# Pair slots from bfloat16 tables in two parts, and an earlier place for the second layer's expert weights

## The diff under test

Each entry of the tables becomes bfloat16. A pair's number is split into the pair tile (0 to 49) and the row in it plus one (1 to 128), which bfloat16 holds exactly; `to_pair` holds both side by side, and the sum 128 times the first plus the second is taken after the product. `to_row` is built in five parts of 10 pair tiles, and TensorE may start on each part. The count of tiles by expert moves ahead of the tables.

In the second layer, experts 8 to 15 of w2 are issued behind w1 at the start of the mean, with the router's weights, its bias and b1 ahead of them; experts 0 to 7 are issued when the last product of the neighbour sums is done. b2 is issued when the slots are ready. The wait for w2 moves to the first second product. The memory is laid out anew for this: the ring of gathered rows and its tables lie where w2's experts 0 to 7 come later.

```diff
         if layer == 0:
...
         else:
-            q.wait_ge(x_graph, 3 * NT)
...
+            q.wait_ge(n_sums_psum, NI)
+            w2_next_sync(q, range(0, W2_HALF))
...
         q.wait_ge(slots_ready, layer + 1)
         q.wait_ge(mask_ready, layer + 1)
-        for e in range(n_exp):
-            q.dma_start(m.w2[:, e, :, :], w2[e].rearrange("(c p) d -> p c d", p=P)).then_inc(w2_landed, 16)
+        if layer == 0:
+            for e in range(n_exp):
+                q.dma_start(m.w2[:, e, :, :], w2[e].rearrange("(c p) d -> p c d", p=P)).then_inc(w2_landed, 16)
+        else:
+            q.dma_start(m.b2_flat, b2.rearrange("e d -> (e d)").partition_broadcast(P)).then_inc(bias_landed, 16)
+
+    def router_next_sync(q):
+        m = spaces[1]
+        _, b1, _, _, router = (dr[n] for n in MOE[1])
+        q.dma_start(m.wr, router.rearrange("(k p) e -> p k e", p=P)).then_inc(router_landed, 16)
+        q.dma_start(m.bias_r, dr["L1_ffn_gate_b"].partition_broadcast(P)).then_inc(router_landed, 16)
+        with nc.allow_non_contiguous_dma(reason="the first biases, one column per 128 units"):
+            for e in range(EX[1]):
+                q.dma_start(m.b1[:, e, :], b1[e].rearrange("(c p) -> p c", p=P)).then_inc(router_landed, 16)
+
+    def w2_next_sync(q, experts):
+        for e in experts:
+            q.dma_start(spaces[1].w2[:, e, :, :],
+                        dr["L1_ffn_w2"][e].rearrange("(c p) d -> p c d", p=P)).then_inc(w2_landed, 16)
...
         p.wait_ge(tile_row_landed, 32 * (layer + 1))
-        p.wait_ge(w2_landed, 16 * (EX[0] + layer * EX[1]))
         turn_tensor(p, layer, 0)
...
         if step == 4:
-            p.wait_ge(pairs_ready, layer + 1)
             for q in range(2 * NT):
-                o = p.matmul(bank[4][:, 0:NTILES[layer]], m.to_row[:, q, :], m.to_tile[:, q, :], start=(q == 0),
+                if q % PAIR_PART == 0:
+                    p.wait_ge(pairs_ready, (layer * 2 * NT + q) // PAIR_PART + 1)
+                o = p.matmul(bank[4][:, 0:2 * NTILES[layer]], m.to_row[:, q, :], m.to_pair[:, q, :], start=(q == 0),
                              stop=(q == 2 * NT - 1))
             o.then_inc(tokens_psum, 1)
...
     def second_tensor(p, layer, q):
...
+        if q == 0:
+            p.wait_ge(w2_landed, 16 * (EX[0] + layer * EX[1]))
...
         if step == 2:
             for q in range(len(b.chunks)):
                 bucket_positions(v, b, q, m.pos)
+            bucket_tiles(v, b.end, b.n, ntiles, m.compare, m.tiles_f, m.tiles_i).then_inc(tiles_ready, 1)
...
         if step == 4:
             vo.wait()
-            vo(v.tensor_tensor(m.to_row, spread(iota, 1, 2 * NT), spread(m.at_row, 2, P), ALU.is_equal))
             vo(v.tensor_tensor(m.to_tile, spread(iota[:, 0:ntiles], 1, 2 * NT), spread(m.at_tile, 2, ntiles),
                                ALU.is_equal))
-            for k in range(2):
-                vo(v.tensor_scalar(m.token[:, k, :], iota[:, 0:NT], float(P), pair_base[:, k:k + 1], ALU.mult, ALU.add))
-            vo.wait()
-            v.tensor_tensor(m.to_tile, m.to_tile, spread(m.token.rearrange("p k j -> p (k j)"), 2, ntiles),
-                            ALU.mult).then_inc(pairs_ready, 1)
+            vo.wait()
+            vo(v.tensor_tensor(m.to_pair[:, :, 0:ntiles], m.to_tile, spread(iota[:, 0:2 * NT], 2, ntiles), ALU.mult))
+            vo(v.tensor_scalar(m.to_pair[:, :, ntiles:2 * ntiles], m.to_tile, row_count, None, ALU.mult))
+            vo.wait()
+            for a in range(0, 2 * NT, PAIR_PART):
+                v.tensor_tensor(m.to_row[:, a:a + PAIR_PART, :], spread(iota, 1, PAIR_PART),
+                                spread(m.at_row[:, a:a + PAIR_PART], 2, P), ALU.is_equal).then_inc(pairs_ready, 1)
         if step == 5:
             v.wait_ge(tokens_psum, layer + 1)
...
             vo(v.tensor_copy(place, bank[4][:, 0:ntiles]))
             vo.wait()
+            vo(v.scalar_tensor_tensor(place, place, float(P), bank[4][:, ntiles:2 * ntiles], ALU.mult, ALU.add))
+            vo.wait()
...
         if step == 6:
-            bucket_tiles(v, b.end, b.n, ntiles, m.compare, m.tiles_f, m.tiles_i).then_inc(tiles_ready, 1)
...
         for e in range(EX[1]):
             q.dma_start(w1_next[:, e, :, :],
                         dr["L1_ffn_w1"][e].rearrange("(k p) f -> p k f", p=P)).then_inc(next_landed, 16)
+        router_next_sync(q)
+        w2_next_sync(q, range(W2_HALF, EX[1]))
```

More of the change, by code:

```diff
@@ L120, in build @@
     HOOK = 2
+    PAIR_PART = 10
     SUM_BANKS = (6, 7, 3, 1)
@@ L150, in build @@
     valid_row = sbuf("valid_row", [P, 1])
-    pair_base = sbuf("pair_base", [P, 2])
+    row_count = sbuf("row_count", [P, 1])
     stats = sbuf("ln_stats", [P, NT, 6])
@@ L322, in items_vector @@
         v.tensor_scalar(valid_row, iota_item[:, 0:1], float(LAST), None, ALU.is_lt).then_inc(vec_set, 1)
-        for k in range(2):
-            vo(v.tensor_scalar(pair_base[:, k:k + 1], iota_item[:, 0:1], 1.0 + k * NT * P, None, ALU.add))
+        vo(v.tensor_scalar(row_count, iota_item[:, 0:1], 1.0, None, ALU.add))
         v.wait_ge(firsts_landed, 16)
@@ L1305, in expert_space @@
         arena.used = base
[L1306 to L1311, removed]
         if layer == 0:
-            arena.used = now_at
+            m.w1 = arena.take(n_exp, K, F)
+            w2_at = arena.used
+            m.w2 = arena.take(n_exp, FC, D)
+            now_at = arena.used
             m.w1s, m.w2s = arena.take(K, F), arena.take(FC, D)
+            after_now, arena.used = arena.used, now_at
+            m.w1_now = arena.take(2, K, F)
+            assert arena.used <= after_now
             m.b1s = arena.take(FC)
[L1316 to L1319, removed]
+            m.b1 = arena.take(n_exp, FC)
+            m.b2s = arena.take(D)
+            m.wr = arena.take(K, n_exp)
+        else:
+            m.w1 = w1
+            m.wr, m.bias_r, m.b1 = beside_mean
+            arena.used = w2_next_at
+            m.w2 = arena.take(n_exp, FC, D)
+            arena.used = base
         m.pair_w = arena.take(2, NT)
@@ L1324, in expert_space @@
         m.slot_f = arena.take(2, MT)
+        route_at = w2_at if layer == 0 else arena.used
+        if layer == 1:
+            m.w1_now = arena.take(2, K, F)
+        m.b2 = arena.take(n_exp, D)
         work_at = arena.used
         m.rows = arena.take(4, D)
-        m.rows_T = arena.take(2, K, 2 * P)
+        m.rows_T = arena.take(2, K, 2 * P if layer == 0 else P)
         m.hid_s = arena.take(FC, 2 * P) if layer == 0 else None
-        arena.used = w2_at
+        arena.used = route_at
         m.logits = arena.take(NT, n_exp)
         m.hit = arena.take(2, NT, n_exp)
-        m.probs = arena.take(NT, n_exp)
+        m.probs = arena.take(NT, n_exp) if layer == 0 else None
         m.tmp = arena.take(NT, n_exp)
-        m.one = arena.take(4, NT)
         member = arena.take(2 * NT, n_exp, dtype=BF16)
@@ L1338, in expert_space @@
         work = arena.take(2, 512)
+        ranked, arena.used = arena.used, route_at
+        m.to_row = arena.take(2 * NT, P, dtype=BF16)
+        arena.used = max(arena.used, ranked)
+        m.one = arena.take(4, NT)
         small = arena.take(4, n_exp)
@@ L1342, in expert_space @@
         m.pos = arena.take(2 * NT)
-        m.bias_r = arena.take(n_exp)
         m.pos_i = arena.take(2 * NT, dtype=I32)
         m.at_tile, m.at_row = arena.take(2 * NT), arena.take(2 * NT)
[L1346 to L1349, removed]
+        m.to_tile = arena.take(2 * NT, ntiles, dtype=BF16)
+        m.to_pair = arena.take(2 * NT, 2 * ntiles, dtype=BF16)
+        route_end = arena.used
         m.member = member
@@ L1363, in expert_space @@
         m.b1_flat = m.b1.rearrange("p e c -> p (e c)")
-        arena.used = base
+        assert arena.used <= (arena.words if layer == 0 else w2_next_at)
+        assert route_end <= (now_at if layer == 0 else arena.used)
+        arena.used = base if layer == 0 else w2_next_at
         m.picked = arena.take(PICKS, 2, D)
@@ L1371, in build @@
     w1_next = arena.take(EX[1], K, FF[1])
+    beside_mean = arena.take(K, EX[1]), arena.take(EX[1]), arena.take(EX[1], FF[1] // P)
     after_w1 = arena.used
     sums = arena.take(NT, D + 2)
[L1374 to L1380, removed]
     wT = arena.take(2, K, D)
@@ L1386, in build @@
     r_cnt = arena.take(NT)
+    w2_next_at = arena.words - EX[1] * (FF[1] // P) * D
+    W2_HALF = EX[1] // 2
+    assert arena.used <= w2_next_at
+    arena.used = w2_next_at
+    g_ring = arena.take(16, D + 2)
+    wa = arena.take(2, K, D)
+    g_hot = arena.take(2 * G, P)
+    s_dst_i = arena.take(NI, dtype=I32)
+    s_dst_f = arena.take(NI)
+    s_dst = arena.take(NI, dtype=U32)
+    s_loc = arena.take(NI)
     sorted_value = s_dst_f
+    assert arena.used <= arena.words - (EX[1] - W2_HALF) * (FF[1] // P) * D
     spaces = [expert_space(0, 0, None), expert_space(1, after_w1, w1_next)]
@@ L1464, in build @@
     PAIRS = [list(range(a, min(NT, a + 2))) for a in range(0, NT, 2)]
```

(28 more changed lines are left out.)

## What the kernel has to compute

```python
def reference(x, src, dst, ...):
    x = x + L0_gnn(layernorm(x), src, dst, ...)            # two attention layers over the edges
    x = x + L0_ffn(layernorm(x), ...)                      # shared expert + top 2 of 8, F = 1024, gelu
    x = x + L1_gnn(layernorm(x), ..., edge_index)          # the mean over neighbours, below
    x = x + L1_ffn(layernorm(x), ...)                      # top 2 of 16, F = 512, below
    return x

def L1_gnn(x, W1, b1, W2, b2, edge_index):
    dst, nbr = edge_index
    agg = segment_sum(x[nbr], dst)
    cnt = segment_sum(1, dst)
    mean = agg / maximum(cnt, 1.0)
    return x @ W1.T + b1 + mean @ W2.T + b2

def L1_ffn(x, gate_w, gate_b, w1, b1, w2, b2, gamma, beta):
    topk_vals, topk_idx = top_k(x @ gate_w + gate_b, 2)
    topk_w = softmax(topk_vals)
    h = relu(einsum('bsh,ehf->bsef', x, w1) + b1)
    expert_out = einsum('bsef,efh->bseh', h, w2) + b2
    moe = sum(topk_w * take_along_axis(expert_out, topk_idx))
    return layernorm(x + moe) * gamma + beta
```

## Where the time went without the edit

| | us |
|---|---|
| median of 3 runs | 3081.66 (3077.65 to 3081.97) |
| profiled execution, its own time | 3085.65 |
| span of its profile | 3083.9 |
| busy in it: PE (TensorE) | 2164.9 (70%) |
| POOL (GpSimd) | 2011.7 (65%) |
| DVE (VectorE) | 1739.8 (56%) |
| ACT (ScalarE) | 1100.4 (36%) |

### Profiler output for the unedited kernel

The page is one execution under the profiler, slowest core; times in us unless marked ns, Lnnn a source line. Parts: engine busy times, 40 slices in busy tenths (PEclk is TensorE's granted clock), DMA queues, the critical chain, the costliest instruction groups (busy, mean ns, idle before and its releaser), DMA issues.

```text
span 3083.9 us, 39842 instructions
## 1 busy us (share of the span) xinstructions
PE 2164.9 (70%) x10662; PEld 1737.9 (56%) x10662; DVE 1739.8 (56%) x4149; ACT 1100.4 (36%) x2938; POOL 2011.7 (65%) x1998
## 2 busy tenths in 40 slices
PE   4477777765777778459999999716565557449990
PEld 3255555544555555348889999714343335449990
DVE  7678987884777777932322222355554444614337
ACT  1576556644566666222233333320000001103333
POOL 1777767714777777777777777447777773018655
PEclk9678877777777777659999999959987877559995
DMA  5445455524455555160311111273333333242225
GB/s 131 127 130 131 126 120 135 133 71 125 129 132 136 134 135 134 27 194 1 96 38 39 39 38 37 69 236 107 103 103 103 103 104 55 70 123 71 73 63 167
DMA packets 211596, 315.03 MB, mean 102 GB/s; under 512 B 65826, under 2 KB 157045, under 8 KB 211093
## 3 DMA queue, kind: packets, MB, share of 16 engines
q0 software_dynamic: 84048, 198.89, 24.0%
q1 hardware_dynamic: 126342, 113.20, 12.4%
q10 hardware_dynamic: 990, 0.41, 0.1%
HBM read 276.44 MB, written 36.29 MB: 101 GB/s over the span
## 4 chain that ended last, share of the span: by engine, by line
PE 26%; POOL 19%; issue 6%; DMA 4%; DVE 3%; SPq 1%; ACT 0%; DVEq 0%; POOLq 0%
PE bank L1703 10%; PE bank L1792 10%; POOL arena L2067 9%; POOL sorted_places L1287 8%; PE bank L2125 3%; DMA arena<-norm_table,arena 2%; PE bank L1780 1%; PE bank L2092 1%; POOL arena L673 1%; PE bank L1724 1%; DMA arena<-pair_rows 1%; SPq L1505 1%; PE bank L1678 0%; DVE x_nodes L2298 0%; SPq L1486 0%
## 5 line engine op out<-in xcount | busy, mean ns | idle before, releaser
L673 POOL DMA_INDIRECT arena<-table,arena x830 | 811.6, 978 | 347.9 <-issue 234.4
L811 PE MATMUL bank<-arena 128*128 128x264 f32 x1660 | 613.3, 517 | 180.7 <-DVE arena L1009 105.4
L811 PEld LDWEIGHTS bank<-arena 128*128 128x128 f32 x1660 | 383.8, 250 | 293.2 <-issue 84.0
L1287 POOL DMA_INDIRECT sorted_places<-edge_value,edge_place x391 | 433.7, 1109 | 119.1 <-issue 119.1
L2067 POOL DMA_INDIRECT arena<-norm_table,arena x415 | 404.0, 973 | 138.2 <-issue 119.5
L2125 PE MATMUL bank<-arena 128*128 128x258 f32 x830 | 271.2, 483 | 180.7 <-DMA arena<-norm_table,arena 178.6
L1619 ACT ACTIVATE arena<-bank,arena 128x128 f32<-128x128 f32 x704 | 201.5, 369 | 389.5 <-PE bank L1703 389.5
L1703 PE MATMUL bank<-arena 128*128 128x128 f32 x2816 | 336.7, 276 | 0.2 <-DVE arena L1997 0.2
L2125 PEld LDWEIGHTS bank<-arena 128*128 128x128 f32 x830 | 187.8, 237 | 257.3 <-DMA arena<-norm_table,arena 222.2
L1009 DVE TENSOR_TENSOR arena<-arena,bank 128x264 f32 x830 | 313.2, 422 | 28.3 <-PE bank L811 23.5
L2220 DVE TENSOR_TENSOR arena<-arena,bank 128x258 f32 x415 | 175.8, 424 | 270.2 <-PE bank L2125 237.2
(11 more groups left out here) (314 smaller groups left out, 3170.6 us busy)
## 6 DMA issues: line engine op xcount, KB each, us to landing
arena<-local_rows SPq DMA_DIRECT2D x206, 128.0 KB, 3.1
arena<-in_L_ffn_w SPq DMA_DIRECT2D x32, 512.0 KB, 8.7
arena<-table,arena POOLq DMA_INDIRECT x830, 3.2
arena<-pair_rows SPq DMA_DIRECT2D x48, 256.0 KB, 4.4
arena<-in_L_ffn_W1p SPq DMA_DIRECT2D x8, 1024.0 KB, 16.3
arena<-in_L_ffn_W2p SPq DMA_DIRECT2D x8, 1024.0 KB, 12.5
arena<-norm_table,arena POOLq DMA_INDIRECT x415
table<-arena SPq DMA_DIRECT2D x48, 132.0 KB, 1.9
```

The costliest lines, as they stand in the source:

```text
L673: g_.indirect_dma_start(out=ring[:, c % (RING * G), :], out_offset=None, in_=tables[layer], in_offset=bass.IndirectOffsetOnAxis(ap=item_sr ...
L811: p.matmul(bank[SUM_BANKS[i % 4]][:, 0:ROW], sum_hot[:, (g % 3) * G + k, :], ring[:, i % (RING * G), :], start=True, stop=True).then_inc(s ...
L1287: g.indirect_dma_start(out=sorted_places, out_offset=bass.IndirectOffsetOnAxis(ap=edge_at[0:n, c:c + 1], axis=0), in_=edge_value[0:n, c:c ...
```

## A guess before measuring

The prediction took a chain of single steps between neighbour mean and first expert tile to set the second expert layer's time. Gains of 51 and some 3 us, less about 1 and 3, gave about 50: 3031 us, range 3021 to 3045.

## Timing with the edit

The edit saved 1.8% of the run time.

| | before | after |
|---|---|---|
| median, us | 3081.81 (3077.65 to 3083.3) | 3027.53 (3021.86 to 3030.66) |
| ratio, 95% interval | | 0.982 (0.9807 to 0.9834) |
| profiled execution: span, us | 3083.9 | 3020.1 |

The median is 54.3 us lower. The two profiled executions lie 63.8 us apart, more than the medians, and the tables by stretch show where. First the kernel before: start and end of a stretch, its length, busy time (and count) of PE, PEld, DVE, ACT and POOL, the granted clock as a share of the full one, the DMA share and GB/s. The stretches shown are the one ahead of the placing of edges, the placing up to the first gather of the first expert step, the gathers of the mean, the tables with their product in the second expert step, what lies between that product and the first tile's matmuls, and the rest.

The account below looks back on a forecast made before the run.

Parts of the forecast that it names:

- The tables and their product: Second expert layer: three small-table operations of about 3.4 us, large table in five 1.4 us parts; product ends near 2706, not 2724.4.
- The wait for w2: Second expert layer: w2 is there before the slots are known, so the first tile begins near 2713; 51 us gained with the tables.
- b2 beside it: Second expert layer: the load of b2, issued beside the first gathers, may cost 3 us.
- The row writes: Token rows' writes, waiting on SyncE's sixteen bias issues (13.08 us), start some 3 us earlier.
- The earlier tile count: The tile count, moved ahead of the tables, costs about 1 us.
- Nothing in the first expert step: First layer: GpSimd's placing of edges is the chain; new tables occupy VectorE about as long, so no gain is counted.
- The loads beside the mean: Half of w2 and biases slow the mean's 415 gathers by 0.15 us each, losing 62 us: 3094 us; slower 0.03.

## Review

### Why the prediction was right, and where it was not

The forecast was 3031 us, from a sum of about 50 us; the kernel took 3027.53, 54.3 us less than before. The main cause is that two serial pieces went from the chain between the ranking and the first tile of the second expert layer: 19.4 us from the tables and their product, and 29.8 us from the wait for w2 behind it. With the float32 tables in one part put back in both expert steps the kernel took 0.9909 of the time before, with the load of w2 put back behind the slots 0.9913, with both new 0.982: about 0.9% each, and within their intervals the two losses add up to the gain.

**The tables and their product: right.** The forecast had the product end some 17.4 us after the first table's start; it ends after 16.4, where it took 35.7 before. The product itself went from 21.6 us in float32 to 50 matmuls that take 4.9 us in one go, at about the same granted clock (0.50 and 0.51 to 0.52), although each is twice as wide. Building the large table in five parts hides all but 1.2 us of it. One of the small operations, the product with a column of row numbers, took 0.97 us, not the 3.4 assumed for each; the parts took the 1.4 expected.

**The wait for w2: right.** Before, the load began only 9 us after the slots, behind the tile count's own round trip to memory (L1944 is the slots' last operation, L1500 the count's return, L1505 w2):

```profile
2725.13 0.20 DVE L1944 TENSOR_SCALAR arena<-arena 128x64 uint32<-128x64 f32 x1
...
2734.19 0.24 SPq L1500 DMA_DIRECT2D arena<-expert_of_tile  x1
2734.54 21.56 SPq L1505 DMA_DIRECT2D arena<-in_L_ffn_w  x16
```

After its last landing the first tile could begin, 40.2 us behind the product. Now 10.4 us pass, and 29.8 are saved. The forecast gave 7 for slots, gather, turning and copying and 3 for b2 beside it. When b2 was made to wait for the first gather, that gather landed after 2.9 us and the first tile began 7.0 us behind the product; beside b2's 2 MB the gather takes 6.97, so b2 costs the first tile 3.4 us. The later b2 gained nothing by the second tile, as the third tile's gather then took 8.6 us. The bare load was not priced alone by the run that put it back, since b2 stood in the queue ahead of it there.

**The row writes: right in direction, half the size.** Three microseconds were expected from freeing SyncE of sixteen bias issues (13.1 us). From the last row of the mean to the router's scores it went from 42.9 to 41.4 us. The rows' passage over TensorE, one in 1.18 us, sets that stretch; before, TensorE had waited for a row once, for 1.38 us. The earlier tile count cost 0.8 us, as the forecast's 1.

**Nothing in the first expert step: this step failed.** It was argued that GpSimd's placing of edges is the chain there and that the new tables keep VectorE busy about as long, so that the placing would be held as long. VectorE was indeed busy a little longer (14.2 us instead of 13.3), but the placing lost only about 5 us instead of 11, and the stretch from its start to the first gather went from 323.4 to 317.0 us. Busy time does not set the loss; the cut of the large table does. With that table built in one operation of 6.83 us, still in bfloat16, one placing was held for 7.26 us and the stretch took 322.9 us. Built in five operations that start 1.4 us apart, it left the first placing beside them at 1.93 us and the next at 1.10 each, against 0.96 alone. That a placing is held at all fits what the Trainium skill says in "SBUF — State Buffer", section "Who interferes with whom": a VectorE instruction with two inputs in SBUF contends with a GpSimd instruction that reads SBUF. The trace agrees; here the indirect DMA, which takes its places from SBUF, ended 0.8 us after the tensor_tensor that ran when it began (7.26 us beside 6.83).

A second chain was overlooked there. TensorE computes the shared expert beside the placing, and the first gather waits for both. Before, the shared expert ended at 1572.59 and the last placing at 1573.09; in the changed kernel at 1557.38 and 1557.84. So the 6.4 us needed both chains to shorten. The bfloat16 product helped TensorE: it occupies it for 2.6 us in this step, and for 11.4 us when the float32 tables were put back, where GpSimd had placed all its edges and waited 6.59 us for the shared expert.

**The loads beside the mean: harmless, as the sum had it.** This was the strongest way to be slower. The 415 gathers took 529.2 us before and 529.5 after, and 531.7 with none of w2 loaded beside them. GpSimd's issue, about 0.95 us and 0.30 between two, sets their rate, and it had no part in these loads.

The parts are 49.8 us in the second expert step (from the last row of the mean to the first tile) and 6.4 in the first, 56 in all, near the medians' 54.3. The profiled executions differ by 8.8 us more ahead of any changed work of weight. That stretch took 1241.2 us in the changed kernel, 1241.9 with w2 put back, 1240.2 with b2 later, 1245.8 with the large table in one part, 1249.1 with float32 tables and 1250.0 before. Executions of the changed kernel alone spread over 8.8 us; whether anything but spread is in it stays open.

### What to carry to other kernels

When a chain of short steps precedes a busy loop, read which load ends last ahead of the loop, and issue it where memory and queue are idle, beside work that another engine's issue rate sets; then look which small transfer is now in front of the first gather. A table that one engine builds and another consumes should be cut: here the cut hid most of the product and also let GpSimd's indirect DMAs in. Where two chains end close together, as placing and shared expert did here within 0.5 us, shortening one alone gains almost nothing. Small integers split into two exact parts can take bfloat16 through a matmul, and one fused multiply-add puts them together again.

### What the runs showed of the hardware

- An indirect DMA of GpSimd that begins while a tensor_tensor of VectorE with two inputs in SBUF runs ended 0.8 to 1.0 us after it (7.26 us beside 6.83, 2.95 beside 3.08). Beside five that start 1.4 us apart the first took 1.93 us and the next 1.10 each, against 0.96 alone.
- Two such instructions in a row can hold one indirect DMA through both (9.98 us beside 6.82 and 3.07, in the kernel before). With the same two put back, one was held by the first alone (6.62 us) and the next by the second (2.69). What decides between the two stays open.
- Two transfers in flight at once: a gather of 128 rows that lands in 2.9 us took 7.0 to 8.6 beside one load of 2 MB.
- SyncE's issue is no fixed cost: with w2 behind b2, the first issue of w2 took 0.44 us, one took 4.15, and the later ones about 1.4.
